# Causal mask of one self-attention stage: from VectorE's fused maxima and additions to accumulated bf16 products

## The chip, the cores and the metric

The kernel runs on one NeuronCore of a Trainium2 chip. The metric is the time of one execution on the device, in microseconds (us), lower being better; three executions were timed before the change and one more was profiled. Engines are named as in the profile: PE is TensorE's matmul side and PEld its weight loads, DVE is VectorE, ACT is ScalarE, POOL is GpSimd, SP is SyncE.

## The reference

The reference is a four-layer network on x of 4 x 1024 tokens of width 256: each layer adds a gated attention and a gated feed-forward part. The change is in the first attention of the last layer, a causal self-attention of 16 heads of width 16, whose output h feeds a second attention (not touched):

```python
q = jnp.einsum('bsd,hde->bhse', xq, Wq) + bq[None, :, None, :]
k = jnp.einsum('bsd,hde->bhse', xk, Wk) + bk[None, :, None, :]
v = jnp.einsum('bsd,hde->bhse', xv, Wv) + bv[None, :, None, :]
scores = jnp.einsum('bhqe,bhke->bhqk', q, k) * scale
mask = jnp.tril(jnp.ones((q.shape[2], k.shape[2]), bool))
scores = jnp.where(mask, scores, jnp.finfo(scores.dtype).min)
w = jax.nn.softmax(scores, axis=-1)
out = jnp.einsum('bhqk,bhke->bhqe', w, v)
```

Here the batch is 4, the sequence 1024, and xq = xk = xv is the normalised x.

## The kernel before

`causal_attention` does this stage in one block of programs, one for each engine, which are written out fully and meet only at semaphores. The work is cut into 16 groups n (4 batches x 4 groups of 4 heads), and each group into 12 steps s. There are two passes over the keys.

- **First pass, row maxima.** `row_maxima(n + 1, s, x)` on PE writes products of 128 queries with up to 512 keys, for two heads, into the tile `a_ps`, of which there is one copy. `largest` on DVE reduces it to one maximum for each row and head (`pm`). A step has two such products, x = 0 and x = 1. This pass runs one group ahead of the second. In steps 0 to 3 both products end on the diagonal; in steps 4 to 11 only x = 1 does.
- **Second pass, scores.** `scores(n, s)` on PE writes the transposed products of 128 keys with up to 512 queries, for four heads, into `s_ps`, of which there is also one copy; the negated maximum is a seventeenth row of qT. `exponentials` on ACT turns it into `ET`, and `values` on PE multiplies `ET` by V into `o_ps` one step later. Steps 0 to 3 and 8 to 11 touch the diagonal (widths 512, 384, 256, 128), steps 4 to 7 don't.
- **Items.** Each step may also hold items that share the tile `i_ps`: transposes of x (H), the K, Q and V projections, the transposed maxima (N), the transposed output (OT), and the output projection (T and M).

A head has 16 rows, and each head of a group starts at its own multiple of 32 partitions (`SLOT`). So the products of both passes use 16 or 17 rows each, at four different places of the array; V's, the items' and the new ones use all 128 rows.

The order on PE in a step is: scores, row maxima x = 0, an item, values of the step before, row maxima x = 1, perhaps a second item. PE waits for `exp_done` ahead of the scores and for `a_done` (DVE has read `a_ps`) ahead of each product of the maxima. The order on DVE is: `masked` (the mask added to the diagonal of `s_ps`), `largest` x = 0, an item, `largest` x = 1, an item. An engine works strictly in this order.

The mask before the change: where a product ends on the diagonal, `largest` reduces the plain part in one instruction and the 128 x 128 diagonal with two more (L2249, one for each head: add `cmask`, take the maximum); in the second pass `masked` (L2257) adds `cmask` to four 128 x 128 blocks in PSUM, and ACT waits for it (`cut_done`).

## Time and profile before

| what | value |
|---|---|
| median of three executions | 11245.41 us (11238.26 to 11259.15) |
| profiled execution, its own time | 11245.45 us |
| its span, first to last instruction | 11243.7 us |
| mean granted TensorE clock | 0.833 of full |
| this stage in the trace | about 8973 to 10160 us |
| its part with both passes running | about 9070 to 10160 us |

The engines' busy times are over the whole program; what the change touches is about a tenth of the span. A row of the profile names the line in the kernel, the tile written and those read, and the shape. Each f32 product shows as two MATMUL records. The end of a MATMUL record is modelled, so its start is the surer number. Row numbers (L...) are those of the kernel before; in the kernel after, the same lines stand a few lines off.

### The profile page before, as it was taken

What the parts mean: (1) busy time and instruction counts of PE and PEld (TensorE: products, weight loads), DVE (VectorE), ACT (ScalarE), POOL (GpSimd) and SP (SyncE); (2) the same over time, 40 slices, a digit from 0 to 9 for tenths busy, and PEclk for the clock granted to TensorE, in tenths of its full rate; (3) what the DMA queues carried; (4) which work ended last, traced back from release to release, by engine and by line L of the source; (5) the groups of instructions that cost most, each with busy time, mean ns of one, the idle gap of its engine ahead of it and who ended that gap; (6) DMA issues with size and microseconds to landing.
All of it is one profiled execution on the core that took longest, in us unless ns stands there. A gap on an engine that the chain in (4) does not pass through costs nothing. (4 is left out here: it accounts for less than half of the span.)

```text
span 11243.7 us, 126895 instructions
## 1 busy us (share of the span) xinstructions
PE 8554.5 (76%) x40906; PEld 5937.8 (53%) x40906; DVE 5118.7 (46%) x17384; ACT 3270.9 (29%) x7332; POOL 3252.6 (29%) x3153
## 2 busy tenths in 40 slices
PE   7855555555569999999999972866667689998864
PEld 4634444444447777777777751555555533333532
DVE  4644444444433333333334347155455445553566
ACT  2222222222223333333333332123333222221212
POOL 0067777777730000000000006036666500000000
PEclk9877777777779999999999986968888867776976
DMA  2067777777730000000000001048988700000000
GB/s 67 9 184 203 203 203 203 203 203 203 203 114 4 4 3 4 4 3 4 4 3 4 4 1 68 3 103 178 174 180 183 157 1 1 1 1 22 18 11 15
DMA packets 310944, 887.71 MB, mean 79 GB/s; under 512 B 53586, under 2 KB 110550, under 8 KB 309091
## 3 DMA queue, kind: packets, MB, share of 16 engines
q0 software_dynamic: 245760, 805.50, 28.6%
q1 hardware_dynamic: 64964, 79.70, 2.2%
q8 instruction: 87, 1.43, 0.1%
q14 instruction: 133, 1.09, 0.0%
HBM read 870.70 MB, written 14.29 MB: 79 GB/s over the span
## 5 line engine op out<-in xcount | busy, mean ns | idle before, releaser
L949 PE MATMUL L0e_o_ps<-L0e_ring,L0e_diag 128*128 128x256 f32 x4096 | 1413.3, 520 | 1108.5 <-ACT L0e_diag L897 1108.5
L738 POOL DMA_INDIRECT L0e_ring<-in_L_table,L0e_idx x2048 | 2025.5, 989 | 648.5 <-issue 606.0
L949 PEld LDWEIGHTS L0e_o_ps<-L0e_ring,L0e_diag 128*128 128x128 f32 x4096 | 1090.3, 272 | 1439.8 <-ACT L0e_diag L897 1147.6
L836 DVE CUSTOM_DVE_ANT_0 L0e_ring<-L0e_ring,L0e_hn 128x256 f32<-128x256 f32 x2048 | 731.9, 421 | 1337.8 <-DMA L0e_ring<-in_L_table,L0e_idx 1333.0
L1280 PEld LDWEIGHTS L1a_misc_ps<-L1a_V,L1a_PT 128*128 128x128 f32 (+1 forms) x9216 | 1129.6, 195 | 264.0 <-issue 214.3
L738 POOL DMA_INDIRECT L2e_ring<-in_L_table,L2e_idx x1024 | 1001.1, 978 | 500.9 <-issue 298.7
L1280 PE MATMUL L1a_misc_ps<-L1a_V,L1a_PT 128*128 128x64 f32 (+1 forms) x9216 | 1115.3, 276 | 38.4 <-ACT L1a_PT L1517 38.4
L1236 PE MATMUL L1a_s_ps<-L1a_kT,L1a_qT 128*128 128x512 f32 x2048 | 1012.4, 617 | 0.0
L1587 POOL TENSOR_TENSOR x_res<-x_res,L1n_rows 128x256 f32 x32 | 27.5, 896 | 3399.1 <-DVE L1n_rows L1568 3399.1
L949 PE MATMUL L2e_o_ps<-L2e_ring,L2e_diag 128*128 128x256 f32 x2048 | 563.7, 437 | 465.4 <-ACT L2e_diag L897 464.9
L1462 ACT ACTIVATE L1a_E<-L1a_s_ps,L1a_nmax 128x1101 f32<-128x1101 f32 x512 | 604.5, 1181 | 959.5 <-DVE L1a_nmax L1374 959.5
L949 PEld LDWEIGHTS L2e_o_ps<-L2e_ring,L2e_diag 128*128 128x128 f32 x2048 | 447.4, 223 | 574.7 <-ACT L2e_diag L897 424.1
L1382 DVE TENSOR_SCALAR L1a_O<-L1a_misc_ps,L1a_rl 128x64 f32 x512 | 145.5, 284 | 1239.1 <-PE L1a_misc_ps L1280 1239.1
L1374 DVE TENSOR_REDUCE L1a_nmax<-L1a_s_ps 128x1 f32<-128x1101 f32 x512 | 663.1, 1295 | 43.0 <-PE L1a_s_ps L1247 43.0
L897 ACT ACTIVATE L0e_diag<-ident,L0e_w 128x128 f32<-128x128 f32 x2048 | 624.7, 388 | 0.6 <-issue 0.2
L836 DVE CUSTOM_DVE_ANT_0 L2e_ring<-L2e_ring,L2e_hn 128x256 f32<-128x256 f32 x1024 | 365.0, 421 | 553.3 <-DMA L2e_ring<-in_L_table,L2e_idx 553.3
L1263 PE MATMUL L1a_t_ps<-ident,L1a_E 128*128 128x128 f32 x4096 | 547.4, 277 | 26.8 <-DVE L1a_V L1406 18.0
L904 ACT ACTIVATE L0e_mid<-L0e_dot 128x8 f32<-128x8 f32 x256 | 53.1, 207 | 1698.1 <-DVE L0e_dot L836 1698.1
L2166 PE MATMUL L3a_a_ps<-L3a_kT,L3a_qT 16*128 16x512 f32 (+3 forms) x1536 | 456.5, 680 | 77.8 <-DVE L3a_pm L2249 38.6
L1517 ACT COPY L1a_PT<-L1a_t_ps 128x512 f32<-128x512 f32 x512 | 300.2, 586 | 721.2 <-PE L1a_t_ps L1263 721.2
L1263 PEld LDWEIGHTS L1a_t_ps<-ident,L1a_E 128*128 128x128 f32 x4096 | 472.2, 149 | 38.4 <-issue 25.2
L1236 PEld LDWEIGHTS L1a_s_ps<-L1a_kT,L1a_qT 128*128 128x128 f32 x2048 | 347.0, 189 | 267.0 <-issue 244.9
(490 smaller groups left out, 12606.4 us busy)
## 6 DMA issues: line engine op xcount, KB each, us to landing
L0e_ring<-in_L_table,L0e_idx POOLq DMA_INDIRECT x2048, 3.7
L1m_task<-in_L_tasks SPq DMA_DIRECT2D x8, 2048.0 KB, 7.5
L2e_ring<-in_L_table,L2e_idx POOLq DMA_INDIRECT x1024, 6.9
L0x_n_dram<-L0p_Nst SPq DMA_DIRECT2D x16, 308.0 KB
L3x_n_dram<-L3p_Nst SPq DMA_DIRECT2D x16, 308.0 KB
L0x_N<-L0x_n_dram SPq DMA_DIRECT2D x4, 1152.0 KB, 9.3
L3x_N<-L3x_n_dram SPq DMA_DIRECT2D x4, 1152.0 KB, 9.1
x_res<-in_x SPq DMA_DIRECT2D x1, 4096.0 KB
```

The lines of the kernel that those rows point to most:

```text
L738: pool.indirect_dma_start(ring[:, (c % RC) * K + i, :], None, table, bass.IndirectOffsetOnAxis(ap=idx[u][:, e:e + 1], axis=0)).then_inc(ga ...
L836: tr = dve.tensor_tensor_reduce(down, down, hn[u][:, :], 1.0, 0.0, ALU.mult, ALU.add, dot[:, e:e + 1])
L897: cp = act.mul(diag[:, c % 2, i, :], core.ident[:, :], w[:, e:e + 1])
L949: mm = pe.matmul(o_ps[u][:, :], diag[:, c % 2, i, :], ring[:, (c % RC) * K + i, D:2 * D], start=(c == 0 and i == 0), stop=(c == NC - 1 and ...
L1236: mm = pe.matmul(s_ps[:, at:at + z - a], qT[:, j, i * P:(i + 1) * P], kT[:, a:z], start=True, stop=not diag)
L1263: mm = pe.transpose(t_ps[x][0:z - a, (k - g[0]) * P:(k - g[0] + 1) * P], E[m % 2][:, at:at + z - a], core.ident[:, :])
L1280: mm = pe.matmul(o_ps[m % 2], PT[m % 2][0:z - a, k, :], V[0:z - a, k, j * hd:(j + 1) * hd], start=(k == 0), stop=(k == len(ks) - 1))
L1374: dve.tensor_reduce(nmax[:, u:u + 1], s_ps[:, s_at[u]:s_at[u] + tiles_of(units[m][1])[-1][1]], AX.X, ALU.max, negate=True).then_inc(max_re ...
L1382: dve.tensor_scalar(O[:, i, bass.ds(g * VW + j * hd, hd)], o_ps[m % 2], rl[:, m:m + 1], None, ALU.mult).then_inc(o_done, 1)
L1462: act.activation(E[u][:, 0:kn], s_ps[:, s_at[u]:s_at[u] + kn], ACT.Exp, bias=nmax[:, u:u + 1], accum_out=l[:, m:m + 1]).then_inc(e_ready, 1)
L1517: act.copy(PT[m % 2][0:rows, gr[0]:gr[-1] + 1, :], t_ps[x][0:rows, 0:len(gr) * P].rearrange("p (k q) -> p k q", q=P)).then_inc(tc_act, 1)
L2166: mm = pe.matmul(a_ps[:, h, 0:z - a], qT[n % 3][r, i * P:(i + 1) * P], kT[n % 3][r, a:z], start=True, stop=True)
```

## The change

The mask becomes a product: PE multiplies a 128 x 128 identity in bf16 (`identb`) with `cmask`, now in bf16, and accumulates it onto the diagonal block in PSUM. In the first pass two such products (one for each head) follow the two heads' products wherever these end on the diagonal; in the second pass four of them follow the scores of every step that touches the diagonal. DVE's `masked` and its two masked maxima go, the plain reduction covers the whole width instead, `pm` has two columns rather than three, and ACT no longer waits for `cut_done`. POOL makes `identb` once.

```diff
-        cmask = st.sb("cmask", [P, 2, P])
-        junk = st.sb("junk", [P, 2, P])
+        cmask = st.sb("cmask", [P, 2, P], BF16)
+        identb = st.sb("identb", [P, P], BF16)
...
-        pm = st.sb("pm", [P, TB, HG, 3])
+        pm = st.sb("pm", [P, TB, HG, 2])
...
+            pool.tensor_copy(identb[:, :], core.ident[:, :])
...
                     mm = pe.matmul(s_ps[:, j, 0:w], kT[n % 3][r, k * P:(k + 1) * P], qT[n % 3][r, q0:q0 + w],
-                                   start=True, stop=True)
+                                   start=True, stop=not on_diagonal(s))
+                if on_diagonal(s):
+                    for j in range(HG):
+                        mm = pe.matmul(s_ps[:, j, 0:P], identb[:, :], cmask[:, 1, :], start=False, stop=True)
...
                     mm = pe.matmul(a_ps[:, h, 0:z - a], qT[n % 3][r, i * P:(i + 1) * P], kT[n % 3][r, a:z],
-                                   start=True, stop=True)
+                                   start=True, stop=z < (i + 1) * P)
+                if z == (i + 1) * P:
+                    for h in range(2):
+                        mm = pe.matmul(a_ps[:, h, z - a - P:z - a], identb[:, :], cmask[:, 0, :], start=False, stop=True)
...
-                heads = slice(2 * pair, 2 * pair + 2)
-                w = z - a
-                last = z == (i + 1) * P
-                plain = w - P if last else w
-                if plain:
-                    ins = dve.tensor_reduce(pm[:, i, heads, int(a > 0)], a_ps[:, :, 0:plain], AX.X, ALU.max)
-                if last:
-                    for h in range(2):
-                        ins = dve.tensor_tensor_reduce(junk[:, h, :], a_ps[:, h, plain:w], cmask[:, 0, :], 1.0, 2 * MASKED,
-                                                       ALU.add, ALU.max, pm[:, i, 2 * pair + h, 2:3])
-                ins.then_inc(a_done, 1)
-
-            def masked(n, s):
-
-                dve.wait_ge(s_ready, n * NS + s + 1)
-                diagonal = s_ps[:, :, 0:P]
-                dve.tensor_tensor(diagonal, diagonal, cmask[:, 1, :].unsqueeze(1).to_broadcast([P, HG, P]),
-                                  ALU.add).then_inc(cut_done, 1)
+                dve.tensor_reduce(pm[:, i, 2 * pair:2 * pair + 2, int(a > 0)], a_ps[:, :, 0:z - a], AX.X,
+                                  ALU.max).then_inc(a_done, 1)
...
-                if on_diagonal(s):
-                    act.wait_ge(cut_done, n * diag_all + diag_at[s] + 1)
```

On PE, step 1 of a group and the start of step 2, before: scores (`s_ps`), row maxima (`a_ps`), the transposed maxima (`i_ps`), values (`o_ps`), row maxima, and the next scores.

```order
L2135 MATMUL L3a_s_ps<-L3a_qT,L3a_kT 128x384 x4
L2166 MATMUL L3a_a_ps<-L3a_kT,L3a_qT 128x256 x2
L2199 MATMUL L3a_i_ps<-ident,L3a_mxs 128x128 x4
L2151 MATMUL L3a_o_ps<-L3a_ET,L3a_V 17x512 x4
L2166 MATMUL L3a_a_ps<-L3a_kT,L3a_qT 128x256 x2
```

The same place on PE in the changed kernel, with the next scores at its end.

```order
L2133 MATMUL L3a_s_ps<-L3a_qT,L3a_kT 128x384 x4
L2137 MATMUL L3a_s_ps<-L3a_cmask,L3a_identb 128x128 x4
L2167 MATMUL L3a_a_ps<-L3a_kT,L3a_qT 128x256 x2
L2171 MATMUL L3a_a_ps<-L3a_cmask,L3a_identb 128x128 x2
L2203 MATMUL L3a_i_ps<-ident,L3a_mxs 128x128 x4
L2152 MATMUL L3a_o_ps<-L3a_ET,L3a_V 17x512 x4
L2167 MATMUL L3a_a_ps<-L3a_kT,L3a_qT 128x256 x2
L2171 MATMUL L3a_a_ps<-L3a_cmask,L3a_identb 128x128 x2
L2133 MATMUL L3a_s_ps<-L3a_qT,L3a_kT 128x256 x4
```

Eight products of 128 rows have come into the step. Four stand between the scores and the first row maxima, which were neighbours, and two between the second row maxima and the next scores, which were neighbours too; the other two stand ahead of an item that used 128 rows already.

On DVE, step 10 of a group before: the mask on `s_ps`, the reductions, the two masked maxima with their read-outs, and the item Q.

```order
L2257 TENSOR_TENSOR L3a_s_ps<-L3a_s_ps,L3a_cmask 128x4x128
L2246 TENSOR_REDUCE L3a_pm<-L3a_a_ps 128x2 x2
L2249 ISA L3a_junk,L3a_pm<-L3a_a_ps,L3a_cmask 128x128
L2249 ISA L3a_pm 128x1
L2249 ISA L3a_junk,L3a_pm<-L3a_a_ps,L3a_cmask 128x128
L2249 ISA L3a_pm 128x1
L2287 TENSOR_SCALAR L3a_qT<-L3a_i_ps,L3a_qk_bias 128x512
```

Steps 9 to 11 and the start of the next group on DVE in the changed kernel.

```order
L2275 TENSOR_SCALAR L3a_qT<-L3a_i_ps,L3a_qk_bias 128x512
L2245 TENSOR_REDUCE L3a_pm<-L3a_a_ps 128x2 x2
L2275 TENSOR_SCALAR L3a_qT<-L3a_i_ps,L3a_qk_bias 128x512
L2245 TENSOR_REDUCE L3a_pm<-L3a_a_ps 128x2 x2
L2253 TENSOR_REDUCE L3a_mxs<-L3a_pm 128x16
L2245 TENSOR_REDUCE L3a_pm<-L3a_a_ps 128x2 x3
```

Every product of the first pass now has one reduction behind it, and nothing on DVE reads or writes `s_ps`.

Over the stage, PE gets 1024 such products: 128 runs of four behind scores and 256 runs of two behind row maxima. DVE loses 512 masked maxima with 512 read-outs and 128 additions.

## Rows read from the trace of the kernel before

**Rows 1.** The page, part 1: busy time and share of each engine.

```profile
PE 8554.5 (76%) x40906; PEld 5937.8 (53%) x40906; DVE 5118.7 (46%) x17384; ACT 3270.9 (29%) x7332; POOL 3252.6 (29%) x3153
```

**Rows 2.** Stretch of the stage: length, busy PE, PEld, DVE, ACT, POOL, PEclk, DMA.

```profile
8973.00:10230.00 1257.00, 1128.49 (x5508) 442.44 (x5508) 588.74 (x1700) 335.65 (x289) 5.88 (x8) 0.72 0.01 3
```

**Rows 3.** The page, part 5: row maxima on PE; busy, mean ns, idle ahead.

```profile
L2166 PE MATMUL L3a_a_ps<-L3a_kT,L3a_qT 16*128 16x512 f32 (+3 forms) x1536 | 456.5, 680 | 77.8 <-DVE L3a_pm L2249 38.6
```

**Rows 4.** Waits of PE in the stage: total us, times, longest.

```profile
PE L3a_s_ps L2135 <- ACT L3a_ET L2346: 21.5, 23, 2.2
```

**Rows 5.** The timeline, PE in steps 0 to 2 of one group: start, us.

```profile
9582.81 1.66 PE L2135 MATMUL L3a_s_ps<-L3a_qT,L3a_kT 17*128 17x384 f32 x8 [0.75 <-ACT L3a_ET L2346]
9584.25 1.06 PE L2166 MATMUL L3a_a_ps<-L3a_kT,L3a_qT 16*128 16x256 f32 x4
...
9588.09 0.48 PE L2166 MATMUL L3a_a_ps<-L3a_kT,L3a_qT 16*128 16x256 f32 x2
```

**Rows 6.** The timeline, weight loads about the item K at the high clock.

```profile
9549.91 0.30 PEld L2188 LDWEIGHTS L3a_i_ps<-L3a_kvT,L3a_wk 128*128 128x128 f32 x2 [0.33 <-issue]
9550.45 0.19 PEld L2188 LDWEIGHTS L3a_i_ps<-L3a_kvT,L3a_wk 128*128 128x128 f32 x1 [0.24 <-issue]
9550.88 0.19 PEld L2188 LDWEIGHTS L3a_i_ps<-L3a_kvT,L3a_wk 128*128 128x128 f32 x1 [0.24 <-issue]
9551.83 0.31 PEld L2135 LDWEIGHTS L3a_s_ps<-L3a_qT,L3a_kT 17*128 17x128 f32 x8 [0.76 <-issue]
```

**Rows 7.** The timeline, two later runs of 128 x 128 bf16 products.

```profile
11106.06 1.03 PE L2617 MATMUL L3b_t_ps<-L3b_identb,L3b_aq 128*128 128x128 bf16 x8 [5.63 <-DVE L3b_aq L2521]
11100.16 0.28 PE L2601 MATMUL L3b_h_ps<-L3b_identb,L3b_hq 128*128 128x128 bf16 x2
```

**Rows 8.** Groups of the same products: busy, mean ns.

```profile
L2617 PE MATMUL L3b_t_ps<-L3b_identb,L3b_aq 128*128 128x128 bf16 x256 | 33.1, 311 | 197.5 <-DVE L3b_aq L2521 197.5
L2601 PE MATMUL L3b_h_ps<-L3b_identb,L3b_hq 128*128 128x128 bf16 x64 | 9.0, 224 | 28.6 <-DVE L3b_hq L2521 28.6
```

**Rows 9.** The granted clock about those runs (columns as in rows 2).

```profile
11106.00:11107.30 1.30, 1.24 (x9) 0.99 (x10) 0.91 (x4) 0.17 (x1) 0.00 (x0) 0.50 0.00 0
11099.90:11100.60 0.70, 0.53 (x5) 0.26 (x3) 0.53 (x1) 0.17 (x2) 0.00 (x0) 0.85 0.00 0
```

**Rows 10.** The timeline, DVE in step 11 of one group.

```profile
9504.52 0.96 DVE L2246 TENSOR_REDUCE L3a_pm<-L3a_a_ps 128x2 f32<-128x768 f32 x1 [1.23 <-PE L3a_a_ps L2166]
9505.40 0.28 DVE L2249 CUSTOM_DVE_ANT_0 L3a_junk<-L3a_a_ps,L3a_cmask 128x128 f32<-128x128 f32 x1
...
9505.82 0.08 DVE L2249 DVE_READ_ACCUMULATOR2_ANT L3a_pm<- 128x1 f32 x1
```

**Rows 11.** Groups on DVE by shape: busy us, mean ns, idle ahead.

```profile
L2246 DVE TENSOR_REDUCE L3a_pm<-L3a_a_ps 128x2 f32<-128x1024 f32 x128 | 156.9, 1226 | 122.1 <-PE L3a_a_ps L2166 116.6
L2257 DVE TENSOR_TENSOR L3a_s_ps<-L3a_s_ps,L3a_cmask 128x512 f32<-128x512 f32 x128 | 89.2, 697 | 108.6 <-PE L3a_s_ps L2135 108.3
L2246 DVE TENSOR_REDUCE L3a_pm<-L3a_a_ps 128x2 f32<-128x256 f32 x64 | 27.3, 426 | 68.1 <-PE L3a_a_ps L2166 66.3
```

**Rows 12.** The timeline, exponentials of step 0 of one group.

```profile
9580.88 1.88 ACT L2346 ACTIVATE L3a_ET<-L3a_s_ps 128x2048 f32<-128x2048 f32 x1 [4.44 <-DVE L3a_s_ps L2257]
```

**Rows 13.** The timeline, exponentials of steps 6 and 7 in two groups.

```profile
9542.85 1.88 ACT L2346 ACTIVATE L3a_ET<-L3a_s_ps 128x2048 f32<-128x2048 f32 x1 [1.82 <-PE L3a_s_ps L2135]
9546.83 1.88 ACT L2346 ACTIVATE L3a_ET<-L3a_s_ps 128x2048 f32<-128x2048 f32 x1 [2.10 <-PE L3a_s_ps L2135]
9614.95 1.88 ACT L2346 ACTIVATE L3a_ET<-L3a_s_ps 128x2048 f32<-128x2048 f32 x1 [4.71 <-PE L3a_s_ps L2135]
9622.03 1.88 ACT L2346 ACTIVATE L3a_ET<-L3a_s_ps 128x2048 f32<-128x2048 f32 x1 [5.20 <-PE L3a_s_ps L2135]
```

**Rows 14.** The granted clock about those steps (columns as in rows 2).

```profile
9536.80:9570.90 34.10, 33.11 (x196) 12.96 (x196) 18.35 (x45) 11.95 (x9) 0.00 (x0) 1.00 0.00 0
9591.40:9629.00 37.60, 35.56 (x144) 12.20 (x136) 14.47 (x48) 8.70 (x7) 0.00 (x0) 0.50 0.00 0
```

More of the change, by code:

```diff
@@ L2005, in on_diagonal @@
         return k * P >= qb * QB
-    diag_at, diag_all = counts([int(on_diagonal(s)) for s in range(NS)])
     def maxima(s):
@@ L2091, in causal_attention @@
         exp_done = st.sem("exp_done")
-        cut_done = st.sem("cut_done")
         pv_done = st.sem("pv_done")
@@ L2318, in _ @@
                 for s in range(NS):
-                    if 0 <= n < NB_ and on_diagonal(s):
-                        masked(n, s)
                     if 0 <= n + 1 < NB_:
```

## The prediction

> **What bounds the kernel now.** I read the page's busy shares first: PE is busy for 76% of the span, DVE for 46% [rows 1]. That is a mean over many stages, so I cut out the one that changes: in its 1257 us PE is busy for 1128 (90%) and DVE for 589 (47%), at a granted clock of 0.72 [rows 2]. VectorE, which the change relieves, is idle for more than half of the stage; TensorE, which it loads, is the engine with hardly any room. What can be won from DVE is only what PE waits for. The line groups say how much: ahead of the products of the row maxima PE stood idle for 77.8 us in all, nearly all of it for DVE to have read the single `a_ps` [rows 3]; ahead of the scores it waited 21.5 us for ACT's exponentials, in 23 waits [rows 4]. The long waits that the profile puts beside the mask (ACT for DVE) are idle time of an engine that has plenty.
>
> The timeline shows the same in single steps. In step 0 of a group the link is: scores, mask, exponentials, next scores, and PE waits 0.75 us at its end [rows 5, 12]. In step 1 PE never waits: from its scores at 9582.81 to its second row maxima at 9588.09 its work stands end to end, 5.28 us [rows 5], while DVE's addition lies beside it.
>
> **What the change adds to PE.** First the products: 128 x 4 + 256 x 2 = 1024 of 128 x 128 in bf16. The trace has none in this stage, but such runs later on. Eight took 1.03 us, the last of them 0.31 (the group's mean), so the other seven advance by (1.03 - 0.31) / 7 = 0.103 us each, at a granted clock of 0.50, the 1.2 GHz level. Two took 0.28 with a last one of 0.22, so 0.06 each, where the clock was mostly the 2.4 GHz level (0.85) [rows 7 to 9]. A stage clock of 0.72 is 44% of the time at the high level, so 0.44 x 0.06 + 0.56 x 0.103 = 0.084 us each and **86 us** in all; the ends are 61 and 105.
>
> Second the change of shape, which the code hides. The products of both passes use 16 or 17 rows of the array and stand next to each other; the new ones use all 128. What a passage between the two costs is seen about the item K at the high clock. Its loads start at 9549.91, 9550.45 and 9550.88: the first product takes 0.54, the next 0.43, so 0.11 of the first load is exposed. The last of the four starts at about 9551.31 and streams to 9551.74; the next scores' loads come at 9551.83, 0.09 later [rows 6], and I give them the same 0.11. So a passage costs 0.20. How many are new? Behind scores (128 runs) both the way in and the way out are new, since row maxima follow. Behind row maxima x = 1 in steps 0 to 6 and 11 (8 x 16 = 128 runs) both are new, since scores follow. The other 128 runs stand ahead of an item or of values, which had the passage already. That is 512 passages, **102 us** at 0.20. Both ends: 0.10 if the bf16 load is mostly covered and only the gap stays (51 us), 0.30 if at the low clock gap and load are half as long again (154 us). I take 0.20 because it is the one passage that I can read; the second pass's overlap of row maxima with scores, lost too, I leave unpriced.
>
> The Trainium skill, page "TensorE: Matmul & The Clock Gate", "Part 2: What happens when you issue a matmul", says that PE pulls a weight load ahead of running matmuls when row groups don't conflict or when it goes to the background buffer. By that second clause a passage would be free and the sum would be 102 us smaller. The row above shows the load of a 128-row product starting only once the 16-row products are done, so the trace speaks for a conflict here. The same page's "Part 3: Packing small matmuls" lets 16-row products at different row groups run at once; a full-array product between two such runs gives that up, which speaks against this change.
>
> **What it takes off.** (a) A reduction of 768 elements with its two masked maxima and their read-outs runs from 9504.52 to 9505.90, 1.38 us; one reduction of 1024 takes 1.23, so 0.15 less for each of 192 products. The 64 without a plain part go from 0.50 (9505.40 to 9505.90) to 0.43 [rows 10, 11]. Together 192 x 0.15 + 64 x 0.07 = 33 us shorter reads of `a_ps`. PE waits behind about half of them: **15 us** (ends 0 and 33).
> (b) `masked`, 128 x 0.70 = 89 us of DVE [rows 11]. On the path it lies only in the link of step 0 [rows 12], 16 x 0.70 = 11 us, and there four products and a passage (4 x 0.103 + 0.20 = 0.61) take its place: **2 us** (ends 0 and, if PE's whole wait for ACT went, 21).
> (c) Part of the new PE work falls where PE waited anyway: the scores' four products in steps 0, 2, 3 and 11 run while DVE is still reading `a_ps` (up to the 77.8 us of rows 3; I take **30**), and in step 0 ahead of ACT (16 x 0.75 = **12**). The two products behind row maxima fill nothing, as they are inside the loop product, read, product, which PE waits on.
> (d) POOL's `identb`, once, is ahead of consts, while PE waits for weights to land: nothing; uncovered it would be under 1 us.
>
> Sum: 86 + 102 - 15 - 2 - 30 - 12 = **+129 us**. The profiled execution took 11245.45 us, the median 11245.41, so no shift is needed: **11374 us**. With all costs at their low ends and all gains at their high ones: 61 + 51 - 33 - 21 - 78 = -20; the other way 105 + 154 = +259. What is late next is everything: in steps 1 and 7 to 10 PE has no gap to absorb anything.
>
> **Rivals.**
> - *The clock rises (the other side).* Steps 6 and 7 of two groups do the same work in 3.98 us where the clock is 1.00 and in 7.08 where it is 0.50 [rows 13, 14]. The low level holds for 56% of the stage's 1090 us with both passes, 610 us; at the ratio of those steps 610 x (1 - 3.98 / 7.08) = 267 us would come back if it went altogether, and the products and passages would cost 35 less. If the new 128-row products lifted 60% of it, 160 + 35: 11374 - 195 = 11179; from two thirds of that on it is faster than before. For it: each group goes through the low level anew, so the stage is near the edge. Against: PE was 95% busy in the low stretch too [rows 14], so there is little idle to fill. 0.14. The skill's clock-gate page ("Part 1: The HAM clock gate") ties the rise to a sustained busy PE; its rule would work this way if the gaps close.
> - *The clock falls.* The passages are short idle gaps, 2 to 4 in a step. If these cost a quarter of the high stretch (4 us a group more), 16 x 6 = 96 us on top: 11470. 0.10.
> - *Passages are free* (the load is pulled ahead after all): 11374 - 102 = 11272, hardly slower. 0.10.
> - *DVE's relief is worth its full end*, PE's waits going as (a) to (c) at their best with mid costs: 188 - 132 = +56, 11301; the forecast's low part. That the change doesn't do what it says is excluded: the order has all 1024 products in and all 640 DVE masks out.
>
> **Chances.** Forecast, +30 to +225 us: 0.66. Clock up: 0.14, nearly all faster. Free passages: 0.10, half within 22 us. Clock down: 0.10. A change of 0.2% (22 us) is about what a measurement can tell from none. Faster 0.15, within 0.2% 0.08, slower 0.77. The range from 11235 to 11470 leaves out most of the clock-up case and the upper half of clock-down. The likeliest case alone spans 11275 to 11470.
>
> **What would show it.** In the profile after, PE's busy time in the stage grows by some 100 to 200 us and the stage from about 1090 to 1220 us for both passes; weight loads of the new products start about 0.1 us behind the 16-row products; two neighbouring new products start 0.06 or 0.10 us apart; step 1 grows by about 1.5 us, step 0 hardly; ACT's idle time moves from DVE to PE; PE's idle time ahead of the row maxima is smaller. The prediction is wrong if the granted clock of the stage leaves 0.72 by more than 0.05, or if loads of `identb` run under the products ahead of them.

## The result, and the profile after

The changed kernel is slower: 11316.78 us, median of four runs (11296.35 to 11323.81), against 11241.83 for four runs of the kernel before on the same chip; the ratio is 1.0061, with a 95% interval of 1.0044 to 1.0079. On a second chip its median was 11268.46 against 11205.82, ratio 1.0059 (1.0045 to 1.0073). So the mask by products costs 63 to 75 us, some 0.6%. The forecast was +129 us, with a range of -10 to +225: the sign is right and the time is in the range, but the step is about half as large as forecast.

The profiled execution took 11296.35 us. The first PE product of this stage started at 8961.8 us, against 8979.5 before, so that untouched stages account for 18 us less; the stage is therefore compared by itself below.

The page, part 1, of the changed kernel (before: [rows 1]).

```profile
PE 8646.7 (77%) x41930; PEld 5959.9 (53%) x41930; DVE 5003.1 (44%) x16296; ACT 3272.0 (29%) x7332; POOL 3239.3 (29%) x3154
```

The changed kernel's stretch with both passes, from the first exponentials of the stage to the last ones (length, busy PE, PEld, DVE, ACT, POOL, PEclk, DMA), and then four groups of its lines (busy, mean ns, idle ahead).

```profile
9062.20:10248.20 1186.00, 1142.41 (x6240) 437.25 (x6244) 434.47 (x559) 326.73 (x274) 0.00 (x0) 0.76 0.00 1
```

```profile
L2167 PE MATMUL L3a_a_ps<-L3a_kT,L3a_qT 16*128 16x512 f32 (+3 forms) x1536 | 445.8, 665 | 51.1 <-DVE L3a_pm L2245 50.2 <-DVE L3a_qT L2275 0.8
L2171 PE MATMUL L3a_a_ps<-L3a_cmask,L3a_identb 128*128 128x128 bf16 x512 | 87.1, 263 | 0.0
L2137 PE MATMUL L3a_s_ps<-L3a_cmask,L3a_identb 128*128 128x128 bf16 x512 | 60.0, 251 | 0.0
L2330 ACT ACTIVATE L3a_ET<-L3a_s_ps 128x2048 f32<-128x2048 f32 x192 | 278.6, 1451 | 746.5 <-PE L3a_s_ps L2137 485.9 <-PE L3a_s_ps L2133 260.6
```

The same stretch of the kernel before.

```profile
9076.40:10194.30 1117.90, 1035.55 (x5248) 398.56 (x5248) 548.53 (x1582) 325.74 (x274) 0.00 (x0) 0.74 0.00 1
```

The stretch is 68 us longer. DVE's busy time falls by 114 us, PE's grows by 107, and PE is now busy for 96% of it. PE's idle time ahead of the row maxima falls from 77.8 us [rows 3] to 51.1 over the whole stage, and most of ACT's idle time, which was for DVE (401 us over all shapes; step 0 in [rows 12]), is now for PE's mask products (485.9 us). The granted clock of this stretch is 0.76, not 0.74.

The changed kernel's waits of PE in that stretch (total us, times, longest).

```profile
PE L3a_a_ps L2167 <- DVE L3a_pm L2245: 36.8, 75, 0.8
PE L3a_s_ps L2133 <- ACT L3a_ET L2330: 6.6, 8, 1.6
```

Together 43.4 us; length less busy time says the same (1186.0 - 1142.4 = 43.6). In the kernel before it was 1117.90 - 1035.55 = 82.4 us, 21.5 of it for ACT [rows 4] and 58.2 for DVE, in these two rows. So 39 us of waits went, and what came in is work.

```profile
PE L3a_a_ps L2166 <- DVE L3a_pm L2246: 29.6, 54, 0.8
PE L3a_a_ps L2166 <- DVE L3a_pm L2249: 28.6, 47, 1.1
```

The timeline of the changed kernel, PE, from the scores of step 1 to those of step 2 (before: [rows 5]).

```profile
9591.50 1.66 PE L2133 MATMUL L3a_s_ps<-L3a_qT,L3a_kT 17*128 17x384 f32 x8
9593.10 0.61 PE L2137 MATMUL L3a_s_ps<-L3a_cmask,L3a_identb 128*128 128x128 bf16 x4
9593.64 1.22 PE L2167 MATMUL L3a_a_ps<-L3a_kT,L3a_qT 16*128 16x256 f32 x4
...
9597.72 0.70 PE L2167 MATMUL L3a_a_ps<-L3a_kT,L3a_qT 16*128 16x256 f32 x4
```

From the scores to the first row maxima it takes 2.14 us where it took 1.44 [rows 5], so four products with their way in and out cost 0.70 at the 1.2 GHz level. From the scores to the second row maxima it takes 6.22 us where it took 5.28.

The weight loads of the changed kernel at the 2.4 GHz level.

```profile
9632.01 0.31 PEld L2133 LDWEIGHTS L3a_s_ps<-L3a_qT,L3a_kT 17*128 17x128 f32 x8 [0.76 <-issue]
9633.08 0.23 PEld L2137 LDWEIGHTS L3a_s_ps<-L3a_cmask,L3a_identb 128*128 128x128 bf16 x4 [0.76 <-issue]
9633.41 0.30 PEld L2167 LDWEIGHTS L3a_a_ps<-L3a_kT,L3a_qT 16*128 16x128 f32 x4
```

No load of `identb` runs under the scores. The first comes 1.07 us after the first load of the scores, four products take 0.33, and only then do the row maxima load.

### The profile page after: what moved, and what is told of

Same layout as the page of the kernel before. It is cut to its first block and busy times, and to the rows that moved or that the text cites. A ratio compares the mean times of both kernels' runs of the same rounds, so it can differ in the third digit from the quotient of the medians.

```text
span 11294.2 us, 127854 instructions
## 1 busy us (share of the span) xinstructions
PE 8646.7 (77%) x41930; PEld 5959.9 (53%) x41930; DVE 5003.1 (44%) x16296; ACT 3272.0 (29%) x7332; POOL 3239.3 (29%) x3154
## 3 DMA queue, kind: packets, MB, share of 16 engines
q14 instruction: 125, 1.02, 0.0%
## 5 line engine op out<-in xcount | busy, mean ns | idle before, releaser
L2245 DVE TENSOR_REDUCE L3a_pm<-L3a_a_ps 128x2 f32<-128x1024 f32 (+3 forms) x384 | 368.0, 958 | 695.7 <-PE L3a_a_ps L2171 424.5
L2330 ACT ACTIVATE L3a_ET<-L3a_s_ps 128x2048 f32<-128x2048 f32 x192 | 278.6, 1451 | 746.5 <-PE L3a_s_ps L2137 485.9
```

The lines of the kernel that those rows point to most:

```text
L2245: dve.tensor_reduce(pm[:, i, 2 * pair:2 * pair + 2, int(a > 0)], a_ps[:, :, 0:z - a], AX.X, ALU.max).then_inc(a_done, 1)
L2330: act.activation(ET[g % 2][:, :, 0:w], s_ps[:, :, 0:w], ACT.Exp).then_inc(exp_done, 1)
```

## Where the work of one step goes

The clearest reading is a place where neighbours were parted. In step 5 the row maxima x = 1 are followed by the scores of step 6 and their own successors. First the kernel before, PE, at a granted clock of 0.50.

```profile
9612.40 0.58 PE L2166 MATMUL L3a_a_ps<-L3a_kT,L3a_qT 16*128 16x128 f32 x2
9612.42 1.22 PE L2135 MATMUL L3a_s_ps<-L3a_qT,L3a_kT 17*128 17x512 f32 x2
9612.78 0.42 PE L2166 MATMUL L3a_a_ps<-L3a_kT,L3a_qT 16*128 16x128 f32 x2
9612.99 1.92 PE L2135 MATMUL L3a_s_ps<-L3a_qT,L3a_kT 17*128 17x512 f32 x6
9614.28 1.92 PE L2166 MATMUL L3a_a_ps<-L3a_kT,L3a_qT 16*128 16x512 f32 x4
```

The same place in the changed kernel, also at 0.50.

```profile
9168.09 0.80 PE L2167 MATMUL L3a_a_ps<-L3a_kT,L3a_qT 16*128 16x128 f32 x4
9168.82 0.39 PE L2171 MATMUL L3a_a_ps<-L3a_cmask,L3a_identb 128*128 128x128 bf16 x2
9169.14 2.09 PE L2133 MATMUL L3a_s_ps<-L3a_qT,L3a_kT 17*128 17x512 f32 x8
9171.01 1.92 PE L2167 MATMUL L3a_a_ps<-L3a_kT,L3a_qT 16*128 16x512 f32 x4
```

Before, the scores of other heads began 0.02 us after the row maxima: both use 16 or 17 rows at different places of the array and ran side by side. After, they begin 1.05 us later, behind the mask. From these row maxima to the next ones it was 1.88 us and is 2.92. This lost overlap is what the prediction named and left unpriced.

The rows also say how the 1.04 us divide. Row maxima take 0.73, the two products 0.32 and the scores 1.87 until the next row maxima start. Without the products but one behind the other, row maxima and scores would take 2.60, and side by side they took 1.88. So 0.72 us goes with the lost overlap, and 0.32 is the two products with the way out. (What the row maxima take longer for having to end ahead of the products, if anything, is in the 0.73 and so in the 0.72; the rows don't tell it apart.)

How much overlap there is to lose depends on the step. This is the changed kernel from the second row maxima of step 1 to the next ones, at a clock of 0.50 too.

```profile
9668.08 1.22 PE L2167 MATMUL L3a_a_ps<-L3a_kT,L3a_qT 16*128 16x256 f32 x4
9669.24 0.39 PE L2171 MATMUL L3a_a_ps<-L3a_cmask,L3a_identb 128*128 128x128 bf16 x2
9669.56 1.24 PE L2133 MATMUL L3a_s_ps<-L3a_qT,L3a_kT 17*128 17x256 f32 x8
9670.73 0.61 PE L2137 MATMUL L3a_s_ps<-L3a_cmask,L3a_identb 128*128 128x128 bf16 x4
9671.27 1.01 PE L2167 MATMUL L3a_a_ps<-L3a_kT,L3a_qT 16*128 16x384 f32 x2
```

That is 3.19 us, where the kernel before took 2.17 (9302.44 to 9304.61). The products have 0.32 and 0.54 of the 1.02 us that came in; the rest, 0.16, goes with the overlap (1.16 + 1.17 - 2.17).

The Trainium skill, page "TensorEngine Tiling (Array Packing)", section "Key Properties", says that changing the tiling mode, and not just the tile, drains TensorE. The trace agrees: the 128-row load begins only behind the 16-row products, in the places shown here. The clause that the prediction weighed (the Trainium skill, "TensorE: Matmul & The Clock Gate", Part 2: a load into the background buffer is pulled ahead) is not what these rows show. The change of shape by itself is nevertheless short: the two products of 0.32 us would stream for 0.21 at the forecast's 0.103 each, which leaves some 0.11 us.

## The experiments

In the diffs, "-" is the changed kernel and "+" the experiment, except where said. Times are medians, and each ratio is against the kernel before on the same chip; the experiments ran on three chips. A difference "at one clock" is worked out below, from the stretch of the profiled execution.

### No products at all

```diff
-                                   start=True, stop=not on_diagonal(s))
-                if on_diagonal(s):
-                    for j in range(HG):
-                        mm = pe.matmul(s_ps[:, j, 0:P], identb[:, :], cmask[:, 1, :], start=False, stop=True)
+                                   start=True, stop=True)
...
-                                   start=True, stop=z < (i + 1) * P)
-                if z == (i + 1) * P:
-                    for h in range(2):
-                        mm = pe.matmul(a_ps[:, h, z - a - P:z - a], identb[:, :], cmask[:, 0, :], start=False, stop=True)
+                                   start=True, stop=True)
```

> The changed kernel without its 1024 identity products: no mask is applied in either pass, all else (one plain reduction for each product on DVE, no addition to the scores, no wait of ACT for it) as changed. It prices DVE's relief alone, and, against the changed kernel's +75 us, the products. My theory (PE bounds the stage, DVE's work mostly lies beside it): 15 to 55 us faster than before, so the products and passages cost 90 to 130 us. Rival A (the relief is large and a mid-sized product cost hides it): 80 us or more faster than before. Rival B (relief is worth nothing, products cost little): within 10 us of before.

Measured: 11169.70 us against 11214.60, ratio 0.9964 (0.9953 to 0.9976), -45 us by the medians. This kernel's waits of PE in its stretch:

```profile
PE L3a_a_ps L2164 <- DVE L3a_pm L2239: 49.4, 91, 0.9
PE L3a_s_ps L2133 <- ACT L3a_ET L2324: 7.9, 13, 1.7
```

They are 57.3 us, where the kernel before was idle for 82.4: 25 us less. The waits for DVE ahead of the row maxima fell by 9 (58.2 to 49.4), those for ACT ahead of the scores by 14 (21.5 to 7.9). So DVE's relief is real and worth more than the 17 us credited, but even a mask that cost nothing would win only some 45 us. The changed kernel, at +63 to +75, is some 115 us above this one, inside the 90 to 130 expected.

### All products on top of DVE's masking

Against the kernel before; both masks are applied.

```diff
+        identb = st.sb("identb", [P, P], BF16)
+        cmb = st.sb("cmb", [P, 2, P], BF16)
...
-                                   start=True, stop=True)
+                                   start=True, stop=not on_diagonal(s))
+                if on_diagonal(s):
+                    for j in range(HG):
+                        mm = pe.matmul(s_ps[:, j, 0:P], identb[:, :], cmb[:, 1, :], start=False, stop=True)
...
-                                   start=True, stop=True)
+                                   start=True, stop=z < (i + 1) * P)
+                if z == (i + 1) * P:
+                    for h in range(2):
+                        mm = pe.matmul(a_ps[:, h, z - a - P:z - a], identb[:, :], cmb[:, 0, :], start=False, stop=True)
```

> The kernel before with the 1024 products added and all of DVE's masking kept (the mask is applied twice; the result is the same). It prices the products and passages without any relief. My theory: PE's added work at the measured shape, less what falls into waits, +100 to +150 us on the kernel before. Rival A (relief large): +150 us or more, since the changed kernel is at +75 with the relief in. Rival B (relief nothing): +65 to +85, as the changed kernel. If relief and cost add up, this minus the changed kernel equals what the kernel without products gains.

Measured: 11317.41 us against 11214.60, ratio 1.0094 (1.0079 to 1.0109), +103 us. The products cost 103 us on top of the old kernel and 115 on top of the one with no mask: one figure from two sides, against the 146 us (188 less the 42 for filled waits) of the prediction. Both lie inside what was expected.

### Only the first pass, and only the second pass

In the first of these two kernels `masked`, `cut_done` and ACT's wait are as before and the scores have no products; in the second one `largest` is as before (three columns of `pm`, two masked maxima) and the row maxima have none.

```diff
                 i, pair, a, z = maxima(s)[x]
...
-                                   start=True, stop=z < (i + 1) * P)
-                if z == (i + 1) * P:
-                    for h in range(2):
-                        mm = pe.matmul(a_ps[:, h, z - a - P:z - a], identb[:, :], cmask[:, 0, :], start=False, stop=True)
+                                   start=True, stop=True)
```

(That is the core of the second one; the first one takes out the four products of `scores` in the same way.)

> Only the row maxima get their mask from the products (512, in 256 runs of two); the second pass keeps DVE's addition and ACT's wait for it. My theory prices it at 512 x 0.084 = 43 for the products and 256 passages, 0.10 in and 0.20 out, 38, less 15 for shorter reads: about +50 to +65 us. Rival (a run of two ahead of an item or of values hides in its weight load, and the first pass is the cheap half): +10 to +35 us.

> Only the scores get their mask from the products (512, in 128 runs of four); the first pass keeps DVE's masked maxima. My theory: 43 for the products and 38 for 256 passages, less about 40 that falls where PE waited for DVE or ACT and 2 for the link of step 0: about +30 to +45 us, the cheaper half. Rival (the addition was on the path in more steps than step 0): no slower than before, -20 to +10 us. If the halves are independent, the two together give the changed kernel's +75.

Measured: first pass alone 11247.65, ratio 1.0029 (1.0017 to 1.0041), +33 us; second pass alone 11288.73, ratio 1.0069 (1.0056 to 1.0082), +74 us, both against 11214.60. The second pass alone costs as much as the whole change, which no adding up of steps explains. The stretches of the two kernels do (first, then second):

```profile
9039.80:10212.20 1172.40, 1113.76 (x5726) 421.31 (x5724) 516.70 (x685) 325.63 (x274) 0.00 (x0) 0.73 0.00 1
```

```profile
9028.30:10253.40 1225.10, 1177.64 (x5760) 452.43 (x5764) 467.23 (x1459) 326.40 (x274) 0.00 (x0) 0.69 0.00 1
```

The second was granted 0.69, the first 0.73. A step at a fixed clock shows no such surplus: step 5, which has no products in the second kernel, takes 6.60 us there at a clock of 0.50 (6.59 before), and 7.66 in the first kernel, as in the changed one. Both expectations missed: the first pass cost less than the +50 to +65 expected (its rival had +10 to +35), the second more than +30 to +45. At one clock, below, they cost the same, so the second pass is not the cheap half that was expected.

### The same products in 16-row strips

The products use 16 rows of the array at the place of their own head; the mask is zero, so the kernel leaves it out.

```diff
+                        r = slice(j * SLOT, j * SLOT + HD)
+                        mm = pe.matmul(s_ps[:, j, 0:P], identb[r, :], cmask[r, 1, :], start=False, stop=True)
...
+                        r = slice((2 * pair + h) * SLOT, (2 * pair + h) * SLOT + HD)
+                        mm = pe.matmul(a_ps[:, h, z - a - P:z - a], identb[r, :], cmask[r, 0, :], start=False, stop=True)
```

> The changed kernel with each product cut to the 16 rows of its own head's row group and a mask of zeros (no mask is applied in either pass): as many products, loads and columns, but nothing that uses the whole array, so no passage between 16-row and 128-row work. Against the kernel without products (-45 us) and the changed kernel (+75): if the passages carry the cost as I read them (256 in at 0.10, 256 out at 0.20 = 77 us), this one is at +0 to -25. Rival A (the products' own streaming carries it): within 20 us of the changed kernel. Rival B (passages are all of it, 16-row products of different row groups run side by side): -25 to -45, as without products.

Measured: 11197.43 us against 11205.82, ratio 0.9987 (0.9976 to 0.9997), -8 us. That is inside the 0 to -25 expected. As many products of as many columns cost 37 us over the kernel without any (-45), not 115. PE in step 5 of this kernel:

```profile
9137.31 0.58 PE L2168 MATMUL L3a_a_ps<-L3a_kT,L3a_qT 16*128 16x128 f32 x2
9137.33 1.22 PE L2133 MATMUL L3a_s_ps<-L3a_qT,L3a_kT 17*128 17x512 f32 x2
...
9137.90 0.32 PE L2173 MATMUL L3a_a_ps<-L3a_cmask,L3a_identb 16*128 16x128 bf16 x2
9138.01 2.02 PE L2133 MATMUL L3a_s_ps<-L3a_qT,L3a_kT 17*128 17x512 f32 x6
9139.20 1.92 PE L2168 MATMUL L3a_a_ps<-L3a_kT,L3a_qT 16*128 16x512 f32 x4
```

The scores begin 0.02 us after the row maxima again, and from row maxima to row maxima it is 1.89 us, as before (1.88). So most of the price is that of using all 128 rows, not that of the number of instructions, of bf16 or of accumulating. In 16-row strips the columns are cheap as well, since they stream beside other products.

### The mask first

The full mask, but the products come first where 128-row work stands ahead (row maxima x = 1, and scores of steps 8 to 11), and the heads' products accumulate onto it, cut at the block's edge.

```diff
+                first = last and x == 1
+                if first:
+                    for h in range(2):
+                        pe.matmul(a_ps[:, h, z - a - P:z - a], identb[:, :], cmask[:, 0, :], start=True, stop=False)
...
+                    for u, v in ((z - P, z), (a, z - P)) if first and z - a > P else ((a, z),):
+                        mm = pe.matmul(a_ps[:, h, u - a:v - a], qT[n % 3][r, i * P:(i + 1) * P], kT[n % 3][r, u:v],
+                                       start=not first, stop=u == a and (first or not last))
```

> The full mask in both passes, but the identity products stand ahead of the head's products (which then accumulate onto the block) wherever 128-row work precedes them: row maxima x = 1 in all steps, behind values, and scores of steps 8 to 11, behind an item. Some head products are cut in two at the block's edge. 128 + 64 runs lose a passage in and out at the ends (those with an item behind had none): by the reading 128 x 0.30 + 64 x 0.30, less the cut's loads. Passage theory: 30 to 55 us below the changed kernel, +20 to +45 on before. Rival (streaming carries the cost): within 15 us of the changed kernel.

Measured: 11275.20 us against 11205.82, ratio 1.0072 (1.0056 to 1.0089), +69 us. PE in step 5:

```profile
9285.00 0.39 PE L2173 MATMUL L3a_a_ps<-L3a_cmask,L3a_identb 128*128 128x128 bf16 x2
9285.32 0.58 PE L2178 MATMUL L3a_a_ps<-L3a_kT,L3a_qT 16*128 16x128 f32 x2
9285.33 1.22 PE L2138 MATMUL L3a_s_ps<-L3a_qT,L3a_kT 17*128 17x512 f32 x2
...
9287.20 1.92 PE L2178 MATMUL L3a_a_ps<-L3a_kT,L3a_qT 16*128 16x512 f32 x4
```

The step does what was meant: the overlap is back (scores 0.01 after row maxima), and this place takes 2.20 us in place of 2.92. But the whole kernel is no faster than the changed one, which ran at 1.0059 on this chip. Here the forecast from the steps failed (+20 to +45 expected), and in the medians its rival holds. What stands against the saving is the clock: over all its timed runs the mean granted clock of the whole kernel is 0.8352, that of the changed kernel 0.8377 (six runs each). By the conversion below that is 30 us, as much as this kernel saves at one clock (29 us). It also has 924 more records of products in the stretch (7164 for 6240).

### The changed kernel and the kernel before, again

No edit. They tell how much two executions of one kernel differ within the stage.

> The changed kernel once more, as the measure for the other kernels on this chip and for how much its stage and its clock differ from execution to execution: +60 to +90 us on before. If the clock is set by the order of work, the stage's mean granted clock comes out at 0.76 again.

> The kernel before once more, one look: its stage from the first to the last exponentials took 1118 us at a clock of 0.73; a second profile within 15 us and 0.01 says that differences of 30 us between stages are not chance.

Measured: the changed kernel 11268.46 against 11205.82, ratio 1.0059 (1.0045 to 1.0073); the kernel before, one execution, 11214.78. The changed kernel's stretch in its new profile, then that of the kernel before.

```profile
9047.30:10261.60 1214.30, 1171.75 (x6240) 446.12 (x6244) 434.15 (x559) 326.56 (x275) 0.00 (x0) 0.74 0.00 1
```

```profile
9025.40:10167.00 1141.60, 1059.67 (x5248) 406.35 (x5248) 548.47 (x1582) 325.70 (x276) 0.00 (x0) 0.72 0.00 1
```

The same program takes 28 us longer at 0.74 than at 0.76, and 24 us longer at 0.72 than at 0.74. The changed kernel's median was as expected; the two other expectations failed. Its clock did not come out at 0.76 again, and the kernel before did not repeat within 15 us and 0.01. So a difference of under 30 us between two stretches is no finding until the clock is taken out of it.

### Twice the products, and short ones

```diff
-                    for j in range(HG):
-                        mm = pe.matmul(s_ps[:, j, 0:P], identb[:, :], cmask[:, 1, :], start=False, stop=True)
+                    for again in (False, True):
+                        for j in range(HG):
+                            mm = pe.matmul(s_ps[:, j, 0:P], identb[:, :], cmask[:, 1, :], start=False, stop=again)
```

(The same for the row maxima. Below, the short ones: 128 rows but 2 columns, of a zero mask.)

```diff
-                        mm = pe.matmul(s_ps[:, j, 0:P], identb[:, :], cmask[:, 1, :], start=False, stop=True)
+                        mm = pe.matmul(s_ps[:, j, 0:2], identb[:, :], cmask[:, 1, 0:2], start=False, stop=True)
```

> The changed kernel with every run of identity products given twice in a row (eight behind scores, four behind row maxima; the mask is added twice, the result is the same): 1024 more products of the same shape and not one more passage. Theory as put before: 1024 x 0.084 = +86 us on the changed kernel, +150 on before. Rival (what costs is the passage and the overlap that it ends, products are cheap because they fill waits): +40 us or less on the changed kernel.

> The changed kernel with products of 2 columns in place of 128, of a mask of zeros (no mask is applied in either pass): all loads and passages stay, nearly all streaming goes. Without products the kernel was at -45 us, with them at +66 to +75. Theory as put before (86 for streaming, 77 for passages, some of both in waits): +5 to +30 us on before. Rival (the passage and the lost overlap carry nearly all): +40 to +65. If the two ends are right, this and the kernel with products given twice lie on a line through the changed kernel.

Measured: twice 11321.69, ratio 1.0097 (1.0082 to 1.0112), +112 us; short 11296.66, ratio 1.0073 (1.0059 to 1.0087), +87 us, both against 11209.67. PE in step 5 of the short ones:

```profile
9297.66 0.80 PE L2167 MATMUL L3a_a_ps<-L3a_kT,L3a_qT 16*128 16x128 f32 x4
9298.39 0.21 PE L2171 MATMUL L3a_a_ps<-L3a_cmask,L3a_identb 128*128 128x2 bf16 x2
9298.53 2.09 PE L2133 MATMUL L3a_s_ps<-L3a_qT,L3a_kT 17*128 17x512 f32 x8
9300.39 1.92 PE L2167 MATMUL L3a_a_ps<-L3a_kT,L3a_qT 16*128 16x512 f32 x4
```

With hardly a column to stream, this place still takes 2.73 us: 0.85 of the 1.04 us that came in is the lost overlap (0.72), the change of shape and what two products of 2 columns cost at least, and 0.19 the streaming of two full ones. Yet in the whole kernel the short ones are not faster than the full ones. In the medians the doubled ones are 37 to 49 us above the changed kernel, near the rival's 40 or less and far from the 86 expected, and the short ones, at +87, are outside both ranges (+5 to +30, +40 to +65). The three don't lie on a line. Their clocks differ: the stretch of the short ones was granted only 0.70, that of the doubled ones 0.77 (short, then twice):

```profile
9025.20:10237.70 1212.50, 1174.48 (x6240) 443.24 (x6244) 435.43 (x559) 326.33 (x275) 0.00 (x0) 0.70 0.00 1
```

```profile
9042.50:10291.30 1248.80, 1205.93 (x7228) 506.53 (x7232) 434.17 (x559) 327.66 (x275) 0.00 (x0) 0.77 0.00 1
```

### The second pass alone, again

No edit to the kernel of the second pass alone: is 0.69 its own?

> One more look at the kernel with only the second pass on PE, whose stage ran at a granted clock of 0.69 against 0.73 before. If the drop belongs to the order of work, it is below 0.71 again; if it was chance, it is at 0.72 to 0.74 and the stage from first to last exponentials is near 1160 us instead of 1225.

Measured: one execution, 11268.84 us (+59 on this chip), with a stretch of 1196.0 us at 0.71. It is 29 us shorter than in its first execution, at 0.02 more, between the two outcomes that were set out (below 0.71, or 0.72 to 0.74 and near 1160 us). The timed runs say more: in all five runs of this kernel the whole-kernel clock was 0.827 to 0.832, in the fifteen of the kernel before on that chip 0.832 to 0.836. So a low clock came with this kernel, though this one further execution, on another chip, had 0.834 over the whole kernel.

### All stretches side by side

Three kernels were profiled twice, and their stretches moved by 12 to 15 us for 0.01 of the clock ((1141.6 - 1117.9) / 2, (1214.3 - 1186.0) / 2, (1225.1 - 1196.0) / 2). I put every stretch to 0.74 with 13 us per 0.01. (The steps of [rows 13] give an estimate of their own: at their ratio 1200 us x 0.02 x (1 - 3.98 / 7.08) / (1 - 0.52 x 0.44) = 14 us per 0.01.) That is good to some 10 us, since the clock is read to two places.

| kernel | stretch, us | clock | at 0.74 | against before | median against before |
|---|---|---|---|---|---|
| before, two executions | 1117.9, 1141.6 | 0.74, 0.72 | 1117 | 0 | 0 |
| no products | 1101.6 | 0.73 | 1089 | -28 | -45 |
| strips | 1110.8 | 0.75 | 1124 | +7 | -8 |
| first pass | 1172.4 | 0.73 | 1159 | +42 | +33 |
| second pass, two executions | 1225.1, 1196.0 | 0.69, 0.71 | 1159 | +42 | +74 |
| short | 1212.5 | 0.70 | 1160 | +43 | +87 |
| mask first | 1184.5 | 0.74 | 1184 | +67 | +69 |
| changed, two executions | 1186.0, 1214.3 | 0.76, 0.74 | 1213 | +96 | +63 to +75 |
| on top | 1232.7 | 0.74 | 1233 | +116 | +103 |
| twice | 1248.8 | 0.77 | 1288 | +171 | +112 |

At one clock the numbers fall into order. The halves nearly add up (42 + 42 against 96). From none to short it is 71 us: the change of shape with the lost overlap. From short to full it is 53 and from full to twice 75: streaming 1024 products. The mask first saves 29. In the medians this is blurred by the clock, in the same direction each time: the short ones and the second pass alone, with the lowest clocks, lose most; the doubled ones, with the highest, win back most. (With the clock of each stretch averaged from the trace's clock records to three places, 0.735 and 0.718 before, 0.763 and 0.742 changed, the changed kernel stands at +104 and no other number moves by more than 7 us.)

The column rests on one or two executions of each kernel, but the timed runs test it. If the whole difference in a kernel's mean granted clock against the kernel before lies in this stage, it can be turned into us at the same 13 per 0.01: 0.001 of 11240 us is 0.0094 of a stage of 1200 us, or 12 us. The short ones' clock is 0.0030 lower (0.8318 against 0.8348), which makes 43 + 36 = +79 us for a median of +87; the second pass alone is 0.0038 lower, +88 for +74; the doubled ones 0.0042 higher, +120 for +112; none 0.0020 higher, -53 for -45; the mask first 0.0002 lower, +69 for +69. The other four (first pass alone, strips, changed, on top) agree within 10 us too. So two things, the work at one clock and the clock, account for all nine medians to within 14 us.

## Why the prediction was right, and where its sizes were off

**The bound.** Right: PE had no room and DVE plenty. DVE's busy time fell by 114 us in the stretch and taking the whole mask away brings at most 45 in the median, 28 of it at one clock.

**Streaming of the products (86).** Right at either level: two more products in step 5 take 0.22 us more at 0.50 and 0.12 at 1.00 (7.66 to 7.88, 4.13 to 4.25), so 0.11 and 0.06 each, as forecast. The first two come somewhat cheaper: from the short to the full ones the step grows by 0.18 and 0.08 (7.48 to 7.66, 4.05 to 4.13), so 0.09 and 0.04 each, which is 1024 x (0.56 x 0.09 + 0.44 x 0.04) = 70 us. In the stretches at one clock it is 53 us for the first 1024 and 75 for the next.

**Passages (102).** Here the mechanism of the prediction failed: what a run costs depends on what it parts, not on a fixed 0.20 for each way. Beside the products' own streaming some 0.11 us shows at step 5, where 0.40 was forecast for the way in and out, and 0.72 goes with the overlap, which was left unpriced. In step 1, at the same clock, way in, way out and overlap cost 0.12 together (0.33 less 0.21 of streaming, in the kernel of the first pass alone). So passages were priced too high and the overlap at nothing; the two errors have opposite signs, and that this term came out at the right order (71 us at one clock, none to short) was luck. Behind scores four products cost 0.70 at the low level, where 0.81 (4 x 0.103 + 0.40) was forecast, and 0.44 at the high one for 0.64 (step 9 with the second pass alone takes 3.73 us, 9090.14 to 9093.87, for 3.29 before, 9135.92 to 9139.22). Ahead of scores, where the overlap of row maxima with scores goes, 0.20 is too little. ACT's timeline of the changed kernel shows it, exponentials of steps 5, 6 and 7 at a clock of 0.50 and then at 1.00 (before: [rows 13]).

```profile
9163.64 1.88 ACT L2330 ACTIVATE L3a_ET<-L3a_s_ps 128x2048 f32<-128x2048 f32 x1 [2.49 <-PE L3a_s_ps L2133]
9171.30 1.88 ACT L2330 ACTIVATE L3a_ET<-L3a_s_ps 128x2048 f32<-128x2048 f32 x1 [5.79 <-PE L3a_s_ps L2133]
9179.38 1.88 ACT L2330 ACTIVATE L3a_ET<-L3a_s_ps 128x2048 f32<-128x2048 f32 x1 [6.20 <-PE L3a_s_ps L2133]
...
9258.27 1.88 ACT L2330 ACTIVATE L3a_ET<-L3a_s_ps 128x2048 f32<-128x2048 f32 x1 [2.26 <-PE L3a_s_ps L2133]
9262.61 1.88 ACT L2330 ACTIVATE L3a_ET<-L3a_s_ps 128x2048 f32<-128x2048 f32 x1 [2.46 <-PE L3a_s_ps L2133]
```

Step 6 takes 8.08 us for 7.08 before, and 4.34 for 3.98: 1.00 and 0.36 for one run of two with its passages, where 0.61 (2 x 0.103 + 0.40) and 0.52 were forecast. But this is a dear place. In the kernel of the first pass alone, at 0.50, the way from the second row maxima of a step to the next ones grows by 0.33, 0.17, 0.65, 1.04, 1.04 and 1.19 us in steps 1 to 6 (in step 1 from 2.17 to 2.50, ending at 9049.67; in step 6 from 2.17 to 3.36, 9082.34 to 9085.70). With their mean, 0.74, and step 6's 0.36 at the high level, the 128 such runs cost 128 x (0.56 x 0.74 + 0.44 x 0.36) = 73 us, which is what was forecast for them.

All in all, PE's busy time in the stretch at 0.74 grows from 1035 to 1168 us (1142.4 + 2 x 13), 133 in place of 188. The runs behind scores account for 19 of these 55 us (128 x (0.56 x 0.11 + 0.44 x 0.20), their streaming included); some 35 are not assigned to a place, and rounding of the clock can hide 10 of them.

**Work that falls where PE waited (42).** Too much. The waits are 57.3 us without products and 43.4 with them: 14 us filled, 13 of it ahead of the row maxima (49.4 to 36.8, 30 forecast) and 1 ahead of the scores (7.9 to 6.6, 12 forecast). The other 25 of the 39 us go with DVE's masking alone.

**Relief (15 + 2).** Too little: 25 us of PE's waits go in the kernel without products. By place, with relief and filled waits taken together, the waits ahead of the scores fell by 15 us (21.5 to 6.6, 2 + 12 forecast), as foretold. Those ahead of the row maxima fell by 21 (58.2 to 36.8) where 15 + 30 was forecast, and there the two terms are too large. That the addition lay on PE's path in step 0, as said, shows in the kernel without products: its step 0 takes 3.66 us for 4.44. The three terms together give 133 - 14 - 25 = +94 us, and the stretch at one clock shows +96, for a forecast of +129.

**The clock.** The rival "the clock rises" was partly true. Two executions of the changed kernel show 0.76 and 0.74 for 0.74 and 0.72 before. Over all runs on the second chip, the mean granted clock of the whole kernel is 0.8377 against 0.8354. If all of that lies in this stage, it is 0.0023 x 11240 / 1200 = 0.022 there, some 28 us at 13 us per 0.01, and 96 - 28 = +68 us is what the medians show (+63). It rose far too little for the kernel to come out faster. The prediction's own condition, a change of over 0.05, was not met.

**The steps foretold.** Step 1 was to grow by 1.5 us: at a clock of 0.50 it grew from 5.71 to 7.36, 1.65. Step 0 was to grow hardly, and grew from 4.44 to 4.83. The loads of the new products stand behind the 16-row products, as said. "What is late next is everything" held: PE is 96% busy. The part with both passes was taken too short (1090 us, to 10160); its last exponentials start at 10194, so it is 1118 us, and became 1186.

**Two sums of the rivals.** The "35 less" under the rising clock does not come out of the terms given (products all at the high level would cost 86 - 61 = 25 less), and the falling clock has "4 us a group more" but multiplies 16 by 6; with 4 it would be 64 us, not 96. Neither enters the forecast.

**What stays open.** Why the clock differs between these kernels is only seen together with their shapes, not shown. Long full-array products and a higher clock go together in twice and in the changed kernel, but the strips, which add none, had 0.75. The timed runs show that the clock goes with the kernel and is not chance (short 0.831 to 0.833, twice 0.838 to 0.840), and that it offsets the mask-first kernel's saving, but not what in the kernel sets it. For the same reason the +63 to +75 us are both things together; no run holds the clock fixed.

## What to carry to other kernels

Before work is moved to TensorE because another engine is busier or more awkward, read what that engine makes TensorE wait for: here 82 us of waits stood against 1024 products. A small full-array product put between products of 16 rows costs mainly what it parts (0.72 of 1.04 us in step 5 at the low clock, but little in step 1, where the whole run costs 0.33), so look in the timeline for neighbours that start within hundredths of each other, and put full-array work where full-array work already stands. Where a stage sits between two clock levels, compare single steps at one level and several executions before a difference of 30 us is put down to an edit.

## What the runs showed of the hardware that was not expected

- Products of 16 rows at their own place of the array can be added at about a third of the cost of full-array ones (1024 of them: 37 us over none, for some 115): the step 5 rows of the strips keep the overlap of row maxima and scores (0.02 us apart) with two more products in between.
- The stage's granted clock moves by 0.02 between executions of one kernel, which is 24 to 29 us.
- Fewer columns in the full-array products did not make the kernel faster: 2 in place of 128, with no mask in them, went with a stage clock of 0.70 in place of 0.74 to 0.76, and with a median of +87 us in place of +63 to +75, though at one clock they are 53 us cheaper.
